# One block for four stages: the head of attention moved into the end of the chunk stage, the head of routing into the last attention groups

**Profiler page.** How to read it: one execution, slowest core, us unless ns; L and a number is a source line. 1 busy time by engine, 2 the same in 40 slices (tenths; PEclk the granted TensorE clock), 3 DMA queues, 4 the chain that set the end, 5 groups by cost and what they waited for, 6 DMA issues and landing times.

```text
span 1158.6 us, 17276 instructions
## 1 busy us (share of the span) xinstructions
PE 913.9 (79%) x5376; PEld 722.4 (62%) x5376; DVE 669.8 (58%) x2176; ACT 514.7 (44%) x1245; POOL 525.6 (45%) x469
## 2 busy tenths in 40 slices
PE   5998499999979998699999995666566766766661
PEld 4887466666568886588888874554444554545441
DVE  6776488999647777489998976332322233232210
ACT  4112366666446545367777752332322322232320
POOL 3221845555000000122222213778778888878873
PEclk9999599999999999799999997888988878788986
DMA  6111353333010000013222234777767777877763
GB/s 212 38 45 63 110 191 94 89 110 91 2 31 1 0 0 1 9 42 112 95 83 83 83 137 137 141 156 143 158 132 150 152 147 146 145 158 142 155 122 36
DMA packets 66253, 114.30 MB, mean 99 GB/s; under 512 B 8256, under 2 KB 45760, under 8 KB 66176
## 3 DMA queue, kind: packets, MB, share of 16 engines
q0 software_dynamic: 29776, 55.07, 25.6%
q1 hardware_dynamic: 36400, 58.30, 15.1%
HBM read 73.10 MB, written 40.24 MB: 98 GB/s over the span
## 4 chain that ended last, share of the span: by engine, by line
PE 18%; POOL 17%; issue 16%; DMA 3%; ACT 2%; DVE 1%; POOLq 1%; DVEq 0%
POOL out_rows L1134 9%; POOL z L1123 8%; PE de_ps_x L1202 5%; PE de_ps_gate L1191 4%; PE de_ps_up L1191 4%; PE de_ps_route L1176 3%; DMA out_rows<-z,scatter_idx 2%; ACT de_xT L1337 1%; PE de_ps_x L1168 1%; DMA z<-token_rows,gather_idx 1%; PE de_ps_count L1280 0%; ACT de_x L1329 0%; PE de_ps_gate L1272 0%; DMA token_rows<-de_x 0%; PE de_ps_x L1257 0%
## 5 line engine op out<-in xcount | busy, mean ns | idle before, releaser
L1134 POOL DMA_INDIRECT out_rows<-z,scatter_idx x128 | 204.8, 1600 | 60.5 <-issue 44.9
L1599 DVE TENSOR_TENSOR z<-de_ps_up,z 128x256 f32<-128x256 f32 x64 | 27.2, 425 | 296.1 <-PE de_ps_up L1272 291.1
L1257 PE MATMUL de_ps_x<-const,z 128*128 128x128 f32 x256 | 50.1, 328 | 143.4 <-DMA z<-token_rows,gather_idx 143.3
L1123 POOL DMA_INDIRECT z<-token_rows,gather_idx x128 | 137.4, 1073 | 43.6 <-issue 43.3
L677 DVE SCALAR_TENSOR_TENSOR b_conv<-b_high,bw_dw,b_conv 128x232 f32<-128x232 f32 x384 | 144.9, 454 | 13.5 <-ACT b_conv L600 13.5
L488 POOL DMA_INDIRECT b_rows<-code_table,idx x64 | 100.1, 1564 | 74.9 <-PE b_ps_back L553 58.5
L1373 ACT ACTIVATE z<-de_ps_x 128x512 f32<-128x512 f32 x64 | 38.2, 597 | 209.8 <-PE de_ps_x L1257 209.8
L1257 PEld LDWEIGHTS de_ps_x<-const,z 128*128 128x128 f32 x256 | 32.2, 161 | 152.2 <-DMA z<-token_rows,gather_idx 151.8
L1272 PE MATMUL de_ps_gate<-z 128*128 128x256 f32 x256 | 89.2, 483 | 0.7 <-ACT z L1373 0.7
L1280 PE MATMUL de_ps_count<-z 128*128 128x256 f32 x256 | 88.0, 479 | 0.7 <-DVE z L1599 0.6
L1388 ACT ACTIVATE z<-de_ps_count,z 128x256 f32<-128x256 f32 x128 | 53.7, 471 | 46.0 <-PE de_ps_count L1280 39.7
(11 more groups left out here) (190 smaller groups left out, 2234.7 us busy)
## 6 DMA issues: line engine op xcount, KB each, us to landing
z<-in_experts SPq DMA_DIRECT2D x64, 384.0 KB, 4.0
token_rows<-de_x SPq DMA_DIRECT2D x16, 648.0 KB, 3.4
out_rows<-de_res SPq DMA_DIRECT2D x16, 512.0 KB, 4.4
code_table<-z SPq DMA_DIRECT2D x16, 256.0 KB, 2.0
z<-in_codes_T SPq DMA_DIRECT2D x4, 512.0 KB, 7.5
z<-token_rows,gather_idx POOLq DMA_INDIRECT x128, 4.1
out_rows<-z,scatter_idx POOLq DMA_INDIRECT x128
z<-in_tok_W SPq DMA_DIRECT2D x4, 256.0 KB, 5.3
```

Source lines behind the costliest of these rows:

```text
L1123: nc.gpsimd.indirect_dma_start(ex[s % X_RING][:, hf, :], None, k.token_rows[:, :], bass.IndirectOffsetOnAxis(ap=k.gather_idx[:, s, hf:hf + ...
L1134: nc.gpsimd.indirect_dma_start(out[:, :], bass.IndirectOffsetOnAxis(ap=k.scatter_idx[:, s, hf:hf + 1], axis=0), ey[s % Y_RING][:, hf, :], ...
L1257: mm = nc.tensor.transpose(ex_ps[s % 2][:, h * CAP + hf * P:h * CAP + (hf + 1) * P], ex[s % X_RING][:, hf, h * P:(h + 1) * P], k.ident)
```

**Old kernel.**

| what | us |
|---|---|
| three runs | 1164.06, 1168.72, 1174.11 |
| median | 1168.72 |
| the profiled execution, its own time | 1160.77 |
| span of the profiled execution | 1158.6 |
| busy: TensorE / weight loads | 913.9 / 722.4 |
| busy: VectorE / ScalarE / GpSimd | 669.8 / 514.7 / 525.6 |

**Reference program.**

```
h = codebook_mlp(x)                                  # 8192 token rows of 256
# attention layer, on chunks of 64 rows
Xh = rfft(chunks); X_low, X_high = Xh[:4 bins], Xh[4:33]
A_r, A_i = attention(X_low.real), attention(X_low.imag)      # 16 heads, 4 kv heads, block-causal
A_low  = alpha * A + (1 - alpha) * X_low
A_high = pointwise(gelu(conv7(X_high))) * sigmoid(mean(chunk) @ gate_w.T) + X_high
h = h + irfft([A_low, A_high])
# mixture of experts, on x = layernorm(h)
scores = sigmoid(x @ gate_weight.T)                  # 64 experts, 4 of 8 groups, top 8, at most 256 tokens each
h = h + sum_e w_e * expert_e(x) + shared_down(silu(x @ shared_gate) * (x @ shared_up))
```

**Change tried.** Stages b, c and de become one block, `stage_main`. One area of the on-chip memory, `arena`, is laid out three times over the same words (weights and chunk tiles, attention tiles, routing tiles), and the eight banks of the accumulator memory are shared as `psA` and `psB`. Group 0's query product is issued in the chunk loop's last pair but one, its key and value products in the last pair, its scores (into `psA`) ahead of the last inverse. The 8 attention groups are written out without a hardware loop, and read `low_T` directly, without GpSimd's copy. Low-bins products 0 and 1 are issued in groups 5 and 6, the normalising of routing step 0 in group 6, and its transposes, routing and first up products stand in group 7 where earlier groups have the next group's products. The routing stage's `h` is kept in place in `z`. The gate projection runs once for two pairs instead of once a pair. The routing steps and the expert loop are otherwise the same.

```diff
-                k.q_w = cw.sb("q_w", [P, DH, NH * HD])
-                k.k_w = cw.sb("k_w", [P, DH, NKV * 2 * HD])
-                k.v_w = cw.sb("v_w", [P, DH, NKV * HD])
-                stage_b(nc, d, k)
-                stage_c(nc, d, k)
-        stage_de(nc, d, k, out)
+            stage_main(nc, d, k, out)
 
 
 class Stage:
...
+def stage_main(nc, d, k, out):
...
+        arena = st.sb("arena", [P, 24576])
+
+        weights = Area(arena)
+        q_w, k_w, v_w = (weights.take(DH, n) for n in (NH * HD, NKV * 2 * HD, NKV * HD))
+        o_w = k.o_w
+
+        chunk = Area(arena, weights.at)
+        tokens = [chunk.take(2, 2 * D) for _ in range(RING)]
...
+        attn = Area(arena, weights.at)
+        qT, kT, v, low_rows = [attn.take(NH // 2, P)], [attn.take(NKV, P)], [attn.take(NKV * HD)], [attn.take(D)]
+        prob = attn.take(4, 4, P)
+        top, exp_shift, rsum, rinv = (attn.take(4, 4) for _ in range(4))
+        assert attn.at <= weights.at + 5 * 2 * 2 * D
+        qT.append(attn.take(NH // 2, P))
...
+
+        early = Area(arena, attn.at)
+        x = [early.take(QT, XW) for _ in range(2)]
+        xT = [early.take(DH, QT * P)]
+        assert early.at == 4608 + 2048 + 9824
+        xT_hi, xT_lo = ([round0.take(DH, QT * P)] for _ in range(2))
...
+        late = Area(arena)
+        x += [late.take(QT, XW) for _ in range(2)]
...
+        psA, psB = st.banks("A", 4), st.banks("B", 4)
+        spec_ps, gate_up_ps, gate_turn_ps = psA[:, 0:2, :], psA[:, 2, :], psA[:, 3, :]
+        mix_ps, back_ps = psB[:, 0:2, :], psB[:, 2:4, :]
+        low_ps, x_ps = psA[:, 0:2, :], psA[:, 2:4, :]
...
+        def twos(g):
+
+            return max(2 * g - 1, 0), min(2 * g + 1, PAIRS)
...
+                first, end = twos(g)
+                pe.wait_ge(low_copied, 2 * end)
+                need(pe, gate_ready, g - 1)
+                mean = [k.low_T[:, c, first * 4 * LOWC:end * 4 * LOWC].rearrange("p (q n) -> p q n", n=2 * LOW)[:, :, 0]
...
+            def q_product(g):
+
+                pe.wait_ge(k.c_loaded, 16 * 4)
+                if g == 0:
+                    need(pe, high_copied, BATCHES - 1)
+                if g == 1:
+                    need(pe, max_ready, 1)
+                need(pe, values_act, g - 2)
...
+            def kv_products(g):
+
+                if g == 0:
+                    pe.wait_ge(gate_ready, PAIRS // 2 + 1)
+                    need(pe, gate_copied, BATCHES - 1)
+                if g == 1:
+                    need(pe, max_ready, 3)
...
+            def attend(g):
+
+                ps, par = psA if g == 0 else psB, g % 2
+                need(pe, q_copied, g)
+                need(pe, kv_copied, g)
+                if g == 0:
+                    need(pe, low_scaled, 0)
+                need(pe, probs_act, g - 1)
+                need(pe, probs_dve, g - 1)
...
+            def prob_turn(g):
+                if g == 0:
+                    need(pe, z_done, BATCHES - 1)
+                for n in range(4):
...
+                need(pe, probs_dve, g)
+                if g + 1 < GROUPS:
+                    need(pe, q_copied, g + 1)
+                else:
+                    need(pe, h_ready, 1)
...
                 need(pe, h_ready, s - 1)
+                need(pe, att_ready, s // 2)
+                for step, g in ((0, GROUPS - 3), (1, GROUPS - 2), (2, GROUPS - 1)):
+                    if s == step:
+                        need(pe, values_act, g)
+                        need(pe, values_dve, g)
...
+                if s == 0:
+                    need(pe, low_scaled, GROUPS - 1)
+                    need(pe, att_ready, GROUPS - 2)
...
+            for pair in range(PAIRS):
+                s = 2 * pair
+                spectrum(s + 4)
+                mixing(s)
+                if pair == PAIRS - 2:
+                    q_product(0)
+                spectrum(s + 5)
+                inverse(s - 1)
+                if pair % 2 == 0:
+                    gate_up(pair // 2 + 1)
+                if pair == PAIRS - 1:
+                    kv_products(0)
+                mixing(s + 1)
+                gate_turn(s + 2)
+                inverse(s)
+                gate_turn(s + 3)
+            attend(0)
+            inverse(BATCHES - 1)
+
             pe.wait_ge(k.d_loaded, 16 * 4)
-            low_bins(0)
-            low_bins(1)
-            turn(0, 0)
-            routing(0, 0)
-            pe.wait_ge(weights_split, 2)
-            up(0, 0, 0)
+            for g in range(GROUPS):
+                if g + 1 < GROUPS:
+                    q_product(g + 1)
+                else:
+                    turn(0, 0)
+                prob_turn(g)
+                if g + 1 < GROUPS:
+                    kv_products(g + 1)
+                else:
+                    routing(0, 0)
+                values(g)
+                if g + 1 < GROUPS:
+                    attend(g + 1)
+                else:
+                    pe.wait_ge(weights_split, 2)
+                    up(0, 0, 0)
+                if g in (GROUPS - 3, GROUPS - 2):
+                    low_bins(g - (GROUPS - 3))
+                out_product(g)
...
+            def q_copy(g):
+                need(act, q_mm, g)
+                if g < 2:
+                    act.wait_ge(back_mm, BATCHES - 3 if g == 0 else BATCHES)
...
+                keep(s - 1)
+                if pair == PAIRS - 1:
+                    low_scale(0)
+                gate_copy(s + 2)
+                gelu(pair + 1)
+                gate_copy(s + 3)
+                keep(s)
+                if pair == PAIRS - 2:
+                    q_copy(0)
+            exps(0, 0)
+            exps(0, 1)
+            keep(BATCHES - 1)
+            exps(0, 2)
+            exps(0, 3)
+
+            for g in range(GROUPS):
+                if g + 1 < GROUPS:
+                    q_copy(g + 1)
+                if g == GROUPS - 2:
+                    normalise(0)
+                if g == GROUPS - 1:
+                    turn_copy(0, 0, which=(0,))
+                probs_copy(g)
+                if g + 1 < GROUPS:
+                    low_scale(g + 1)
+                else:
+                    turn_copy(0, 0, which=(1,))
+                values_copy(g)
+                if g + 1 < GROUPS:
+                    for n in range(4):
+                        exps(g + 1, n)
...
+            def kv_copy(g):
+                need(dve, kv_mm, g)
+                if g < 2:
+                    dve.wait_ge(back_mm, BATCHES - 3 if g == 0 else BATCHES)
...
+            for pair in range(PAIRS):
+                marks = [0] * 4
+                convolve(pair + 1, marks, (1, 2, 3))
+                apply_gate(2 * pair)
+                convolve(pair + 1, marks, (4, 5, 6))
+                if pair == PAIRS - 1:
+                    kv_copy(0)
+                apply_gate(2 * pair + 1)
+            ch.restart()
+            for n in range(4):
+                row_max(0, n)
+
+            for g in range(GROUPS):
+                nxt = g + 1
+                for n in range(4):
+                    divide(g, n)
+                if g == GROUPS - 1:
+                    for t in range(2):
+                        stat(1, t)
+                probs_copy(g)
+                if g == GROUPS - 1:
+                    split(0, 0)
+                else:
+                    kv_copy(nxt)
+                values_copy(g)
+                if nxt < GROUPS:
+                    for n in range(2):
+                        row_max(nxt, n)
+                first = g - (GROUPS - 3)
+                if first == 0:
+                    need(dve, z_done, BATCHES - 1)
+                if first in (0, 1):
+                    for b in range(2):
+                        h_half(first, b)
+                if nxt < GROUPS:
+                    for n in range(2, 4):
+                        row_max(nxt, n)
+                att_out(g)
+                if first == 0:
+                    for t in range(QT):
+                        at = stat(0, t)
+                    ch.reach(at)
+                    means(0)
+                if g == 0:
+                    start_routing()
+                if g == 1:
+                    split_shared()
+                if g == GROUPS - 2:
+                    for q in range(2, ROUND):
+                        nc.vector.memset(x[q][:, :, D + E:], 0.0)
+                    nc.vector.memset(wsum, 0.0).then_inc(consts_set, 1)
+                if g < GROUPS - 1:
+                    ch.restart()
+            for t in range(2, QT):
+                at = stat(1, t)
...
```

More of the change, by code:

```diff
@@ new lines, in stage_main @@
+        o_w = k.o_w
+        chunk = Area(arena, weights.at)
+        tokens = [chunk.take(2, 2 * D) for _ in range(RING)]
+        high = [chunk.take(DH, 2, 2, 4, PAD + HIGH) for _ in range(2)]
+        conv = [chunk.take(DH, 2, 8, HIGH) for _ in range(2)]
+        act_in = [chunk.take(DH, 2, 4, 2, LANE) for _ in range(2)]
+        mix = [chunk.take(2 * D) for _ in range(2)]
+        spread = chunk.take(DH * 8, 2, 2, LANE)
```

(166 more changed lines are left out.)

893 lines of the change are left out of this document (301 added, 592 removed).

**Forecast.** TensorE was taken to set the time around both seams, nearly level with VectorE inside the chunk loop. Gains of 5 + 7 + 13.5 = 25.5 us off 1168.7 us gave 1143 us, range 1132 to 1157.

**After the run.** The kernel now needs 1.5% less time.

| what | us |
|---|---|
| before, median of 4 runs | 1166.88 (1164.06 to 1174.11) |
| after, median of 4 runs | 1151.92 (1145.67 to 1153.17) |
| ratio after / before | 0.9853, 95% interval 0.9816 to 0.989 |
| span of the profiled execution after | 1151.4 |

The account below looks back on a forecast made before the run.

Parts of the forecast that it names:

- chunk loop: Chunk stage's loop: dropping every second gate projection returns some 0.6 us a pair in seven or eight pairs, so 5 us.
- first seam: Chunk to attention: 4.9 us from idle and slow first query product, about 2 us from last inverse behind scores; 7 us.
- second seam: Attention to routing, the largest term: 21.7 us fall away, about 3, 2.5 and 2.7 us come back, leaving 13.5 us.
- wait behind the last output product: Start of routing: 2.5 us come back as TensorE waits for step 1's normalised rows.
- VectorE's bound: Chunk loop: VectorE's wait, 0.38 us per half pair for the mixing product, bounds the return to some 0.6 us a pair.
- The attention groups: Attention itself stays as long, its groups full of TensorE work; head work and delayed row maxima are counted at the second seam.
- two delayed groups: Attention's tail: VectorE's additions delay the row maxima of two groups, costing 2.7 us.
- inserted head work: Routing's head work squeezed ahead of the last output product costs about 3 us beyond the idle it fills.

Follow-up runs that it names:

- step 1's head early: Changed kernel with step 1's statistics, means and step 0's gating ahead of the last attention output, and step 0's SiLU ahead of step 1's normalising; 1143.33 us.

**Why the forecast had the direction and not the size.**

The measured change is 15.0 us, by the ratio 0.9853 (0.9816 to 0.989); the forecast was 25.5 us, with a range that held the time. The main cause of the gain is the shorter way from the chunk loop's last transform to the routing products of step 1: 205.4 us before, 191.2 us after. With the head of routing put back behind the last attention group, that way took 196.4 us: 9.1 us of the 14.2 us are there without the second overlap, as much as the first seam gains up to the first transposes of probabilities, and the overlap adds about 5.2 us. Against the forecast's sum, up to step 1's routing: chunk loop 1.8 us lost for 5 us gained, first seam 9.1 us for 7 us, second seam 5.1 us for 13.5 us; together 12.4 us. At the end of the routing steps it is 13.7 us. The direction rests on the right mechanism at both seams. The size failed in two steps, the chunk loop and the wait behind the last output product, each by more than 6 us.

**Chunk loop: forecast 5 us gained, measured 1.8 us lost at its last transform. This step failed outright.** The term was that half as many gate projections let VectorE's bound through, 0.6 us in seven or eight pairs. The loop's middle gave 0.44 us in two pairs; from the eleventh transform to the last it is 113.2 us before and 110.7 to 111.6 us in four profiles of the changed loop. Its start took back more, 3.5 to 5.3 us up to the eleventh transform. Part of that is the order of the first gate copies and the first gelu: with the copies put first again, the fifth transform came 1.0 us sooner, though little of it was left by the eighth. A wait for gathered rows grew from 1.66 to 3.46 us, and stayed at 3.75 us with the routing weights' loads moved away; about half of that growth is TensorE arriving sooner, the cause of the rest is open. Another 0.8 us of the 1.8 us were there before the loop began. The forecast looked only at the loop's middle.

**First seam, from the chunk stage to attention: forecast 7 us, measured 9.1 us.** The idle time, the slow first product and the last inverse behind the scores were the terms. With the head of attention put back behind the chunk stage but inside the one block, 5.6 us of the 9.1 us stayed, about 0.8 us of them in the chunk stage's tail, which has a gate projection fewer. The overlap brought 3.5 us.

**The attention groups: forecast as long as before, but for 2.7 us from two delayed groups and 3 us of inserted head work; measured 7.6 us lost between the first transposes and the last output product**, against 5.7 us forecast. 6.4 us of it fell in the last two groups. VectorE's split of the shared weights, which the forecast did not name, held up an earlier group by 1.2 us, and about 1.9 us is a lowered clock: where the same groups ran at full clock, in the kernel with step 1's statistics and means moved ahead, the loss was 5.7 us. That this equals the forecast's figure is luck in part, as the forecast's two terms do not contain the 1.2 us.

**The wait behind the last output product: forecast 2.5 us, measured about 9 us.** The forecast named step 1's normalised rows as what TensorE would wait for. In the profile TensorE waited 6.31 us for the gating of step 0's up product. The SiLU ahead of that gating had its operand ready, but stood behind step 1's normalising on ScalarE, and the gating itself stood behind step 1's means on VectorE. The granted clock then stood at 0.50 and 12 products took 5.49 us instead of 3.04 us. So 15.5 us went away behind the last output product, up to the second half of the first up product (26.5 us before, 11.0 us after), and not 19.2 us (21.7 less 2.5). With both orders turned round, and nothing else, the wait was gone, the way to step 1's routing was 11.0 us shorter (some 9 us of it this wait and the slow products, the rest the clock in the groups), and the kernel took 1143.3 us, 8.6 us less than the changed kernel. That this is near the forecast's 1143 us is no support for the forecast: it reached that figure without seeing this queue.

The Trainium skill's page "Perfetto Trace Analysis", section "Tensor Engine Instruction (MATMUL, LD_WEIGHTS)", says that the execution queues of ScalarE, VectorE and GpSimd keep strict order. The trace agrees: a SiLU of 0.57 us started at 475.05 us, right behind a normalising of 2.07 us that itself had been waited for since about 466.5 us.

**The second seam as a whole: forecast 13.5 us, measured 5.1 us** from the first transposes to step 1's routing (157.4 us before, 152.2 us after). With routing's head put back behind the last group, the last output product started 6.05 us earlier, counted from the chunk loop's last transform, and step 1's routing only 5.15 us later. The overlap paid in the attention groups much of what it saved behind them.

Not settled is how much of the first overlap shows in the total time: without it the median was 1158.7 us, 6.8 us more than the changed kernel, while its trace shows 3.5 us at the first transposes and 2.0 us at step 1's routing.

**What to carry to other kernels.**

When the head of a stage is issued inside the tail of another, write down, for each engine that runs its work in order, what stands in front of every item that the bottleneck waits for; an item whose operands are ready can still be the one that ends the wait. Work for the step after next belongs behind the item that the next product needs, or so early that it fills an idle stretch ahead of it. And price the inserted work on the engines that pace the tail: here one block in place of two, with the low bins read in place, gave 5.6 us with no overlap at all, while an overlap that took 15.5 us away behind a product gave about 5.2 us net.

**What the runs showed of the hardware.**

The expert stage, the same code before and after and in four variants of the changed kernel, took 455.1 to 465.0 us in their six profiles, so a difference of a few microseconds in one pair of spans says nothing about an early stage; the times of events within a stage repeated far better (from the last transform to the first transposes 38.97 or 38.98 us in four kernels that share that code). The same idle times of TensorE were not always followed by a lower clock: with 1.19 us and 2.33 us idle in groups 6 and 7, the changed kernel's granted clock was 0.64 from 454.0 to 458.8 us, while that of the kernel with step 1's head early stayed at 1.00 from 454.0 to 458.0 us.
